# Gated cross-attention kernel: the opening's rounding and affine work reordered, the first four query tiles summed term by term

**Trace summary.** How to read it: one execution, slowest core, us unless ns; L and a number is a source line. 1 busy time by engine, 2 the same in 40 slices (tenths; PEclk the granted TensorE clock), 3 DMA queues, 4 the chain that set the end, 5 groups by cost and what they waited for, 6 DMA issues and landing times. The chain is left out here.

```text
span 1465.0 us, 22445 instructions
## 1 busy us (share of the span) xinstructions
PE 1440.9 (98%) x7938; PEld 871.0 (59%) x7938; DVE 1267.7 (87%) x1112; ACT 704.3 (48%) x821; POOL 101.8 (7%) x66
## 2 busy tenths in 40 slices
PE   8999999999999999999999999999999999999997
PEld 7887888888887444444444444444444444444774
DVE  6757878878765999999999999999999999996997
ACT  4432222222133565565565655655656656654342
POOL 0400000000000000000000000000000000001775
PEclk9999999999999999999999999999999999999998
DMA  8788777766867255451451452452452352403552
GB/s 279 276 273 263 249 253 242 243 219 234 269 189 238 68 130 181 124 130 40 121 129 44 115 129 48 111 129 52 107 129 58 101 130 58 103 16 91 159 168 87
DMA packets 156991, 219.22 MB, mean 150 GB/s; under 512 B 39696, under 2 KB 89872, under 8 KB 149776
## 3 DMA queue, kind: packets, MB, share of 16 engines
q1 hardware_dynamic: 152816, 212.55, 49.9%
q10 hardware_dynamic: 4128, 6.04, 1.1%
HBM read 133.70 MB, written 84.84 MB: 149 GB/s over the span
## 5 line engine op out<-in xcount | busy, mean ns | idle before, releaser
L1171 ACT ACTIVATE prob<-score_ps 128x1024 f32<-128x1024 f32 x512 | 483.2, 1032 | 199.1 <-PE score_ps L1118 199.1
L1130 PE MATMUL value_ps<-prob,v_st 128*64 128x512 f32 x2048 | 467.7, 598 | 1.2 <-DVE prob L1213 1.2
L1229 DVE TENSOR_TENSOR prob_sum<-prob_sum,prob 128x2048 f32<-128x2048 f32 x192 | 440.1, 2292 | 13.5
L1118 PE MATMUL score_ps<-q_st,k_st 64*128 64x512 f32 x3072 | 395.1, 403 | 2.1 <-PEq L112 2.1
L1118 PEld LDWEIGHTS score_ps<-q_st,k_st 64*128 64x128 f32 x3072 | 272.9, 185 | 172.6 <-issue 105.6
L1213 DVE TENSOR_SCALAR prob<-prob 128x4096 f32<-128x4096 f32 x128 | 292.6, 2286 | 42.2 <-ACT prob L1171 40.0
L1130 PEld LDWEIGHTS value_ps<-prob,v_st 128*64 128x64 f32 x2048 | 135.6, 136 | 267.9 <-issue 265.4
L886 DVE TENSOR_TENSOR k_cos<-k_raw,rope 128x1024 f32<-128x1024 f32 x32 | 39.2, 1224 | 57.2 <-ACT k_raw L716 57.2
L1538 POOL MEMSET unround<- 128x1 f32 x1 | 0.1, 98 | 1271.1 <-POOLq L122 1271.1
L716 ACT ACTIVATE k_raw<-proj_ps 128x1024 f32<-128x1024 f32 x31 | 31.9, 1028 | 107.9 <-PE proj_ps L245 107.0
L725 ACT ACTIVATE v_out<-proj_ps 128x1024 f32<-128x1024 f32 x31 | 31.9, 1029 | 105.6 <-PE proj_ps L245 105.6
(11 more groups left out here) (125 smaller groups left out, 1312.7 us busy)
## 6 DMA issues: line engine op xcount, KB each, us to landing
k_st<-k_scr SPq DMA_DIRECT2D x128, 256.0 KB, 6.2
k_scr<-k_hi SPq DMA_DIRECT2D x64, 256.0 KB, 2.9
v_scr<-v_out SPq DMA_DIRECT2D x32, 512.0 KB, 3.8
k_scr<-k_lo SPq DMA_DIRECT2D x64, 256.0 KB, 4.6
q_st<-q_scr SPq DMA_DIRECT2D x16, 1024.0 KB, 10.8
v_st<-v_scr SPq DMA_DIRECT2D x16, 1024.0 KB, 13.7
q_scr<-q_hi SPq DMA_DIRECT2D x32, 256.0 KB, 5.3
q_scr<-q_lo SPq DMA_DIRECT2D x32, 256.0 KB, 5.7
```

The source lines that it names most:

```text
L1118: last = pe.matmul(score_ps[:, u % BANKS, a, :], k_st[slot][rows, k_part, s * P:(s + 1) * P], q_st[slot][rows, q_part, cols], start=(t == ...
L1130: last = pe.matmul(value_ps[rows, :], v_st[slot][:, s, rows], prob[:, b % 2, i, a * CH:(a + 1) * CH], start=(s == 0), stop=(s == STEPS - 1))
L1171: act.activation(prob[:, b % 2, u % BATCH_UNITS, :], score_ps[:, u % BANKS, :, :], ACT.Exp, scale=SCALE).then_inc(exped, 1)
L1229: dve.tensor_tensor(total, total, halves[j], ALU.add).then_inc(added, 1)
```

**Starting point.**

- median of three runs: 1466.76 us (1462.19, 1466.76, 1467.24)
- profiled execution, span from first to last instruction: 1465.0 us
- TensorE matmul busy: 1440.9 us (98%)
- VectorE busy: 1267.7 us (87%)
- ScalarE busy: 704.3 us (48%)
- mean granted TensorE clock: 0.993 of full speed

**Reference program.**

```python
def layer_norm(x, g, b):
    mu = jnp.mean(x, axis=-1, keepdims=True)
    var = jnp.mean(jnp.square(x - mu), axis=-1, keepdims=True)
    return (x - mu) * jax.lax.rsqrt(var + EPS) * g + b
# x (2, 1024, 512), context (2, 2048, 512), 16 heads of 64, all float32
lat = layer_norm(_layernorm(x), ln_lat_g, ln_lat_b)
ctx = layer_norm(context, ln_ctx_g, ln_ctx_b)
q = lat @ Wq                       # 512 x 1024
k, v = split(ctx @ Wkv)            # 512 x 2048
k = apply_rope(k, cos, sin)
attn = softmax(clip(q @ k.T * scale, -11.0, 11.0))
x = x + tanh(g_xattn) * ((attn @ v) @ Wo + bo)
x = x + tanh(g_ffn) * int8_matmul(_layernorm(x), rhs)   # both sides quantised
```

**Change tried.** The numbers of filler transposes change: 56 to 26 ahead of the first real transposes, 8 after each of the first two groups, and 20 instead of 10 behind the last. On ScalarE the first three affine slabs come first, the first weight half is no longer rounded there, and the second follows behind them. VectorE rounds the first weight half, makes the fourth affine slab from the transposed tokens, rounds the tokens in two halves with a signal behind each, then makes the weight's low part and the tokens' low part. TensorE sums the first four query tiles term by term: the high-by-high term of all four, then the second term of all four, then the third, with a signal to the drains only behind each tile's third term. The remaining tiles keep their order.

```diff
--- before.py
+++ after.py
@@ -320,8 +320,12 @@
     CHUNK = (slice(0, CT), moments_made, meanvar_made, std_made, rstd_made, normed)
     SINGLE = [(slice(t, t + 1), front_moments_made, front_meanvar_made, front_std_made, front_rstd_made, front_normed)
               for t in range(CT)]
-    WARM_EARLY = 56
-    WARM_LATE = 10
+    front_half_made = sem("front_half_made")
+    front_aside_made = sem("front_aside_made")
+    WARM_EARLY = 26
+    WARM_BETWEEN = 8
+    WARM_LATE = 20
+    FRONT_M = INNER // P // 2
     ctok_in = [sem(f"ctok_in{i}") for i in range(2)]
     ctx_moments_made = sem("ctx_moments_made")
     ctx_aggregated = sem("ctx_aggregated")
@@ -622,6 +626,13 @@
                 act.activation(tok[:, k, :], turn_ps[:, k, :], ACT.Identity, bias=gains[:, which + 1, k:k + 1],
                                scale=gains[:, which, k:k + 1]).then_inc(affine_made, 1)
 
+        def front_affine():
+
+            for k in range(KT - 1):
+                act.wait_ge(turned, k + 1)
+                act.activation(tok[:, k, :], turn_ps[:, k, :], ACT.Identity, bias=gains[:, 1, k:k + 1],
+                               scale=gains[:, 0, k:k + 1]).then_inc(affine_made, 2 if k == KT - 2 else 1)
+
         def sqrt_rows(c, slot):
             act.wait_ge(ctx_aggregated, c + 1)
             act.activation(std[:, :], stat[:, slot, 1, :], ACT.Sqrt, bias=eps_col[:, 0:1]).then_inc(ctx_std_made, 1)
@@ -666,9 +677,9 @@
         act.activation(warm[:, 0:1], eps_col[:, :], ACT.Sqrt)
         for part in SINGLE:
             sqrt(0, part)
-        split_weight(0)
         act.wait_ge(gains_in, 16)
-        affine(0)
+        front_affine()
+        act.wait_ge(w_hi_made, 1)
         split_weight(1)
         for n in range(QCH):
             for m in range(MT):
@@ -836,13 +847,40 @@
             dve.tensor_tensor(wq_lo[:, w, :, :], w_stage[:, w, :].rearrange("p (t c) -> p t c", c=WQ_COLS),
                               wq_hi[:, w, :, :].bitcast(F32), ALU.subtract).then_inc(w_lo_made, 1)
 
+        def front_weights():
+            dve.wait_ge(stage_in[0], 32)
+            dve.tensor_copy(wq_hi[:, 0, :, :], w_stage[:, 0, :].rearrange("p (t c) -> p t c", c=WQ_COLS)
+                            ).then_inc(w_hi_made, 1)
+
+        def front_affine():
+            k = KT - 1
+            dve.wait_ge(gains_in, 16)
+            dve.wait_ge(turned, KT)
+            dve.tensor_scalar(tok[:, k, :], turn_ps[:, k, :], gains[:, 0, k:k + 1], gains[:, 1, k:k + 1],
+                              ALU.mult, ALU.add).then_inc(front_aside_made, 1)
+
+        def front_high():
+            dve.wait_ge(affine_made, KT // 2)
+            dve.tensor_copy(tok_hi[:, 0, 0:KT // 2, :], tok[:, 0:KT // 2, :]).then_inc(front_half_made, 1)
+            dve.wait_ge(affine_made, KT)
+            dve.wait_ge(front_aside_made, 1)
+            dve.tensor_copy(tok_hi[:, 0, KT // 2:KT, :], tok[:, KT // 2:KT, :]).then_inc(tok_hi_made, 1)
+
+        def front_low():
+            dve.wait_ge(tok_hi_made, 1)
+            dve.tensor_tensor(tok_lo[:, 0, :, :], tok[:, :, :], tok_hi[:, 0, :, :].bitcast(F32),
+                              ALU.subtract).then_inc(tok_lo_made, 1)
+
         for i, part in enumerate(SINGLE):
             measure(0, 0, part)
             if i:
                 normalise(0, 0, SINGLE[i - 1])
         normalise(0, 0, SINGLE[-1])
+        front_weights()
+        front_affine()
+        front_high()
         wq_rest(0)
-        tok_split(0, 0, tok)
+        front_low()
         wq_rest(1)
         measure(1, 1)
         for n in range(QCH):
@@ -918,6 +956,8 @@
         def turn(n, slot):
 
             pe.wait_ge(normed, n)
+            if n == 1:
+                pe.wait_ge(front_aside_made, 1)
             for k in range(KT):
                 pe.wait_ge(affine_made, KT * (n - 1) + k + 1)
                 for t in range(CT):
@@ -936,14 +976,35 @@
                     last = pe.transpose(turn_ps[:, k, t * P:(t + 1) * P], raw[:, 0, t, k * P:(k + 1) * P], ident[:, :])
                     if t == CT - 1:
                         last.then_inc(turned, 1)
+                keep_busy((WARM_BETWEEN, WARM_BETWEEN, 0, WARM_LATE)[t])
+
+        def front_products():
+
+            terms = [(wq_hi, tok_hi), (wq_lo, tok_hi), (wq_hi, tok_lo)]
+            for t, (w, x_t) in enumerate(terms):
+                for m in range(FRONT_M):
+                    for k in range(KT):
+                        if t == 0 and m == 0 and k == 0:
+                            pe.wait_ge(w_hi_made, 1)
+                            pe.wait_ge(front_half_made, 1)
+                        if t == 0 and m == 0 and k == KT // 2:
+                            pe.wait_ge(tok_hi_made, 1)
+                        if t == 1 and m == 0 and k == 0:
+                            pe.wait_ge(w_lo_made, 1)
+                        if t == 2 and m == 0 and k == 0:
+                            pe.wait_ge(tok_lo_made, 1)
+                        last = pe.matmul(proj_ps[:, m, :], w[:, 0, k, m * P:(m + 1) * P], x_t[:, 0, k, :],
+                                         start=(t == 0 and k == 0), stop=(t == len(terms) - 1 and k == KT - 1))
+                    if t == len(terms) - 1:
+                        last.then_inc(q_summed, 1)
 
         pe.wait_ge(ident_set, 2)
         keep_busy(WARM_EARLY)
         turn_singles()
-        keep_busy(WARM_LATE)
+        front_products()
         for n in range(QCH):
             slot = n % 2
-            for m in range(MT):
+            for m in range(FRONT_M if n == 0 else 0, MT):
                 g = MT * n + m
                 if g >= 4:
                     pe.wait_ge(q_lo_made, g - 3)
```

**Effect.** About level: a run takes 0.36% less time than it did.

The changed kernel took 1459.58 us (median of 10, 1455.88 to 1462.52) against 1465.47 us for the kernel before beside it (median of 10). The ratio is 0.9964, 95% interval [0.9953, 0.9975]: by the ratio 5.3 us less, between 3.7 and 6.9 (the two medians differ by 5.9). Timed again, unedited, it took 1459.56 us against 1462.77 us, ratio 0.9977 [0.9963, 0.9991], which is 3.4 us less, between 1.3 and 5.4. The profiled execution of the changed kernel took 1455.88 us, the fastest of its ten, and that of the kernel before 1466.76 us, near the top of its range, so the two spans differ by 10.9 us, nearly twice what the medians do.

A forecast was written before the change was run, and what follows sets the result against it. TensorE (98% busy) was taken as the bound almost everywhere. An average gain of 3.3 us less 0.5 given back, about 2.8 from a centre near 1466, gave 1463.2 us, range 1459.0 to 1467.0.

The forecast's parts named there:

- The first product would start at 12.8 us: Opening: with affine slabs on ScalarE and the weight rounded on VectorE, the first product starts 2.7 us earlier than 15.49.
- No term would wait: First four query tiles: high term lasts until 16.7 us, second until 20.3; low parts are ready at 15.7 and 18.0.
- The clock might hold or might fall: Opening, at tile 5: 4.3 us earlier if the granted clock holds, 2.6 if it falls as before; 3.3 on average.
- The mixed term: Opening: the average of the holding and falling clock outcomes, counted as a gain of 3.3 us.
- the case where the clock holds: Opening: the four tiles end near 23.8 us and tile 5 starts 4.3 us earlier.
- The fillers: Opening: fewer filler matmuls were named only as a way the clock could stay at half; no separate gain was given.
- The drains would cost a few tenths: After the first four tiles: drains bunch, but VectorE's first q_lo near 23.9 us costs a few tenths at most.
- the strongest way to the other side: Opening: transpose gaps and fewer fillers keep the clock at half for the first term; DMA-bound stretch absorbs the rest: 1467.5 us.
- Half a microsecond would be given back: End of query stage: if transfers feeding the context rows keep their times, TensorE stalls; 0.5 us taken off the gain.

**Why the prediction was right in direction and range, and too small in size.**

The forecast was 1463.2 us, within 0.5%, with a range of 1459.0 to 1467.0. The kernel took 1459.58 us, 0.36% less than before (ratio 0.9964, interval 0.9953 to 0.9975), at the low edge of that range. About 2.8 us less was forecast; 5.3 were measured in the first comparison (3.7 to 6.9) and 3.4 in the second (ratio 0.9977, 0.9963 to 0.9991). The median forecast for the kernel before, 1466, was 0.5 us above the measured 1465.47.

**The main cause** is the opening: TensorE does useful matmuls sooner and without a stop. The second half of the first chunk's query tiles (tile 5) starts at 24.61 and 24.72 us in two traces instead of 28.09. Of these 3.48 us 2.01 are the earlier first product (13.48 instead of 15.49 us), which the new order of the rounding and the affine work gives, and 1.47 are the clock, which no longer falls (the 48 matmuls of the first four tiles take 11.13 instead of 12.60 us). Summing these tiles term by term is what keeps the early products from waiting for the low parts, which are now made after them. The cleanest measure is the pair in which a later collision of VectorE and GpSimd is forbidden on both sides by a semaphore: between those two kernels tile 5 moves by 3.78 us (28.60 to 24.82), the first key product by 3.80 (110.10 to 106.30) and the first score by 3.85 (460.57 to 456.72). TensorE is the bound, and nothing of the lead was given back on the way. A second trace of the changed one of the pair leads by 4.61, 4.61 and 4.65 us. The medians of the pair, 1461.89 and 1456.27 us (ratios to before 0.9989 and 0.9949), are further apart, by 5.6 us. In the traces the rest is falls of TensorE's clock at the start of attention and of the output stage: the trace with the opening of before has both, the two of the changed one none and one. Executions of the pair whose mean granted clock was 0.996 or 0.997 took 1460.3 us on average (four) and 1456.0 (nine), 4.3 us apart, near the opening's 3.85 to 4.65. Whether the change makes those later falls rarer, or chance does, is not shown.

**Step by step.**

- *The first product would start at 12.8 us.* It started at 13.48. The durations were right: the three affine slabs took 2.11 us (2.07 forecast) and the weight's cast 1.22 (1.3). What was late were the real transposes, which ran until 11.4, so that the slabs began at 11.16 and not at 10.6: the fillers ahead of the transposes ran at the slow rate for longer than in the trace of before. In two other traces with the same opening up to there the rate rose sooner, the slabs began at 10.53 and 10.56, and the first product started at 12.85 and 12.88.
- *No term would wait, since the low parts are made behind the high products.* Right: 48 matmuls ran from 13.48 to 24.6 us, 11.1 us against 11.0 forecast. With the same four tiles summed tile by tile TensorE waited 1.47 us for the weight's low part and 1.00 for the tokens', the 48 matmuls took 14.2 us (12.88 to 27.07), and the kernel took 1462.03 us (ratio 0.9989, interval 0.998 to 0.9999). The order of the terms is thus worth 3.1 us at tile 5: without it most of the lead is gone.
- *The clock might hold or might fall, gain 4.3 or 2.6, so 3.3 on average.* It held at 1.00 in the opening of all six traces with the new fillers, and the lead at tile 5 was 3.48. The mixed term was about right by luck: the clock was better and the start later than reckoned, and the two cancelled. In the trace with the earliest start tile 5 came at 23.99, close to the 23.8 of the case where the clock holds.
- *The fillers.* They were counted only for the clock. With the old numbers of fillers in the changed kernel tile 5 started at 25.64, where five traces with the new ones have 23.99 to 24.82. The clock was still at 1.00, and the kernel took 1461.47 us (0.9983, interval 0.9973 to 0.9992, which overlaps the changed kernel's). There 56 fillers held back the real transposes until 10.50 us and ten of them ended 1.00 us before the tokens were rounded.
- *The drains would cost a few tenths, and, as the strongest way to the other side, the clock might stay at half for the whole first term.* Neither came: TensorE has no wait at tile 5, and the 16 products of the first term took 4.04 us at a granted clock of 1.00.
- *Half a microsecond would be given back at the end of the query stage, as the transfers there would keep their times.* This is the step that failed. The transfers moved with the front. The context's row statistics, which had come at 99.58 us, came at 91.60 and, in a second trace of the changed kernel, at 94.12. ScalarE issues their transfer between its drains of query tiles, once VectorE has made the last query chunk's low tokens: at 90.99 us before, at 84.59 and 86.72 in the two traces. TensorE's stalls ahead of the first key product shrank from 3.30 us (0.54 and 2.76) to none in one trace and to 1.21 (0.35 and 0.86) in the other, which lost 0.99 more behind it. With the collision forbidden on both sides there is no stall in either kernel, and the lead stays whole, 3.78 at tile 5 and 3.80 at the first key product.

**What was not seen: a race near 40 us.** VectorE normalises the third token chunk in four slabs, while GpSimd makes the second low part of a context weight. The last slab and GpSimd's subtraction start within about 0.1 us of each other, both before and after the change. If GpSimd gets in first, the slab takes 4.92 us instead of 0.5, the stores and loads behind it are issued late, and TensorE stalls at the end of the query stage. In the kernel before, making GpSimd wait for the end of that normalisation gained 1.6 us (0.9989, interval 0.998 to 0.9998) and removed both stalls. In the changed kernel it brought the median from 1459.56 to 1456.26 us on one chip, 3.3 us, and the range from 9.6 us wide to 2.7. So the change does not remove the collision: one trace, of the fastest execution, escaped it by about 0.1 us, the other, at the median, has it.

**What the 10.9 us between the first two spans are.** The opening gives 3.5. From tile 5 to the first key product the changed kernel's trace gains 3.8 more, 3.3 of them the stalls that the collision leaves in the kernel before. From there to the first score it gains 1.7 (350.4 us against 352.1): behind the stall TensorE's clock had fallen, with 1.74 and 1.91 us for four matmuls instead of 1.07. From the first score to the end it gains 1.9 (997.6 us against 999.5), where the change does nothing: the clock had fallen once more as attention began, and the first 48 score products took 7.59 us instead of 6.72. Four traces without a fall behind the first score have 997.6 to 997.9 us for that stretch, five with one have 998.1 to 999.5, one with two has 1000.5. The one profile of each kernel thus overstates the change.

**A side result that pays nothing.** Fillers alone, added to the kernel before until the tokens were rounded, kept the clock but gave 1464.69 us (1.0006, interval 0.9997 to 1.0016): in that trace tile 5 started at 28.03, as the early fillers ended 1.4 us later than in the trace of before. Why ten executions show no gain is open: the moment at which the fillers speed up varies in the kernel before too.

**What stays open.** How often each kernel collides is not known: of the six traces in which nothing forbids or forces the collision five have it, and five of 22 executions of the changed kernel took less than 1457 us, as ten of 11 with the collision forbidden did. The new order of ScalarE's and VectorE's work was not tried alone, with the old fillers and the tiles summed one by one. Nor is it settled why the row statistics moved by 5.5 us in the colliding trace when tile 5 moved by 3.4; only one trace of the kernel before exists, from an execution of 1466.76 us, above its median of 1462.8 to 1465.5, and its late stall may be larger than the usual one.

**What to carry to other kernels.**

When an operand is made of a high and a low part, sum all tiles' high products first: here 16 matmuls of 0.23 us covered low parts of 2.28 us each, worth 3.1 us. Before writing that a later wait will absorb a gain, look at who issues the transfer it waits for; if that engine's work moves with the front, the wait moves too. And look in one trace for a neighbour that lasts nine times its usual duration: it may be a race that about 0.1 us decides, which a semaphore can settle for good (3.3 us here), and which makes one profile a poor witness of the median. Compare the granted clock of two profiles by stretch before you put the rest of a difference down to the change.

**What the runs showed of the hardware.**

**VectorE held up by GpSimd.** A slab of 128x512 float32 takes 0.53 to 0.6 us. Begun at 42.98 beside a GpSimd subtraction begun at 42.97 it took 4.92, until 47.90, just past the end of that subtraction at 47.62; 40.48 beside 40.47 gave 4.92 again. With the slab first, GpSimd's own span grew from 4.65 to 4.94. The Trainium skill, "SBUF — State Buffer", section "Who interferes with whom", says that the two share a pair of ports as an exclusive lock, that whoever issues first has it for the whole instruction, and that `tensor_scalar` can take part; the traces agree, with 4.92 us. Not every overlap held VectorE up: its first slab at 38.95 ran at its usual rate, although the profile shows GpSimd busy until 39.36; spans of GpSimd are rough.

**The rate of TensorE at the start.** The fillers ran at about 11 in 2 us at first and 20 or 21 later, and the moment of the rise differed from run to run by some 3 us with nothing changed ahead of it, while the column of the granted clock read 1.00 throughout. Busy time by stretch, the kernel before and then the second trace of the changed kernel (TensorE's busy time stands behind the comma, then its count):

```profile
4.00:6.00 2.00, 2.00 (x14) 2.00 (x13) 1.79 (x8) 1.18 (x4) 0.00 (x0) 1.00 0.90 283
6.00:8.00 2.00, 2.00 (x21) 2.00 (x20) 1.92 (x7) 0.42 (x2) 0.00 (x0) 1.00 0.99 351
```

```profile
4.00:6.00 2.00, 2.00 (x11) 2.00 (x10) 1.79 (x8) 1.18 (x4) 0.00 (x0) 1.00 1.00 347
6.00:8.00 2.00, 2.00 (x12) 2.00 (x11) 1.92 (x7) 0.42 (x2) 0.00 (x0) 1.00 1.07 378
8.00:10.00 2.00, 2.00 (x20) 2.00 (x19) 1.88 (x8) 0.29 (x1) 0.00 (x0) 1.00 0.57 136
```

The rise is near 5 us in the first and near 8 in the second. This is why a fixed number of fillers ends at 9.8 us in one execution and 11.2 in another. The Trainium skill, "TensorE: Matmul & The Clock Gate", section "What's actually happening", says that the engine starts at 1.2 GHz, that activity raises it to 2.4, and that the point of the rise varies from run to run; the count of the fillers, which nearly doubles, agrees with that, the column of the granted clock does not show it. The figure that the Trainium skill gives in the same section for the variation, 500 ns either way, is exceeded here: the measured spread is some 3 us.

**The same wait, with and without a fall of the clock.** Ahead of the first score TensorE's wait reads 2.10 us in all ten traces. In four of them the granted clock then fell (0.79 over 464 to 472 us in the kernel before), and the first 48 score products took 7.4 to 7.8 us; in the other six it stayed at 1.00, and they took 6.7. At the start of the output stage it fell in three of the ten, and the first eight products took 3.56 us instead of 2.06 to 2.09. In the opening, waits of 2.66 and 2.34 us were followed by a fall, waits of 1.47 and 1.00 us were not.
